# Attention masks laid down in 32 by 32 pieces, tokens added by VectorE, and new orders of work, in an eight-stage transformer kernel

## The edit

The host now sends two masks (ik and sxs) in both orientations and four copies each, copy j turned by 32 j rows. The causal mask gets the same copies by 32 VectorE copies at the start of the program. A mask is laid down by sixteen matmuls of 32 x 32 pieces for four banks in place of four full ones: in bank j, the piece of output rows g comes from row group (g + j) % 4. No word R is left, so VectorE adds the tokens in every stage, and the carry of A4 goes. The mask of lane 0 in A2 is made by GpSimd. The raw ik masks land in the place of stage F1's weights, whose load now waits for the two masks. All order tables are new: lane 0 now leads, where lane 1 led before.

```diff
 TENSOR = """
-1.M.A0:1342 1.S.A0 0.K.A0:6 1.V.A0:7 0.V.A0:0 1.mT.A0 1.MT.A0 0.M.A0:7506 1.ST.A0 0.S.A0 1.K.A1:2 1.V.A1:4 1.PV.A0.2
...
+0.warm.begin.12:0 0.xT.A0.0:0 0.xT.A0.1:1 0.Q.A0.1:2 1.xT.A0.0:3 1.xT.A0.1:4 0.Q.A0.0:5 0.K.A0:6 1.K.A0:7 0.M.A0:0134
+0.S.A0 0.V.A0:5 1.Q.A0.0:6 1.Q.A0.1:2 1.M.A0:7562 0.mT.A0 1.S.A0 0.MT.A0 0.ST.A0 0.PV.A0.0 1.mT.A0 0.PV.A0.1 1.MT.A0
...
+                def turned_masks(x, s, keys_first, groups):
+
+
+                    for j in groups:
+                        for g in range(4):
+                            rows_in, rows_out = group_rows((g + j) % 4), group_rows(g)
+                            mm = nc.tensor.matmul(by_head(scores(x, s, j)[rows_out, :]), id16[rows_in, rows_in],
+                                                  turned(x, s, keys_first)[rows_in, j, :].unsqueeze(1).broadcast_to([32, GH, N]),
+                                                  start=True, stop=False, skip_group_check=True)
+                    return mm
...
-                            mm = nc.tensor.matmul(dst, id16[:], mask_rows(x, s).unsqueeze(1).broadcast_to([128, GH, N]),
-                                                  start=True, stop=False, skip_group_check=True)
...
-                        mm = nc.tensor.matmul(by_head(scores(x, s, j)[:]), mask_rows(x, s), id16[:].unsqueeze(1).broadcast_to([128, GH, N]),
-                                              start=True, stop=False, skip_group_check=True)
...
+                dve.wait_ge(made_causal, 2)
+                for turned_of, src in ((causal_turned, causal), (causal_t_turned, causal_t)):
+                    for j in range(GROUPS):
+                        for g in range(4):
+                            ins = nc.vector.tensor_copy(turned_of[group_rows((g + j) % 4), j, :], src[group_rows(g), :])
+                    ins.then_inc(turned_made, 1)
...
+                for x in range(B):
+                    sp.wait_ge(*made(x, "mask", "pair"))
                 load_stage(sp, "F1")
...
+        both = np.stack([m, np.swapaxes(m, -1, -2)], axis=-3)
+        turns = np.stack([np.roll(both, 32 * j, axis=-2) for j in range(GROUPS)], axis=-3)
+        return np.moveaxis(turns, -2, -4).reshape(*m.shape[:-2], N, -1)
```

More of the change, by code:

```diff
@@ L65 @@
-0.Y.F1.1
+0.warm.begin.12:0 0.xT.A0.0:0 0.xT.A0.1:1 0.Q.A0.1:2 1.xT.A0.0:3 1.xT.A0.1:4 0.Q.A0.0:5 0.K.A0:6 1.K.A0:7 0.M.A0:0134
+0.S.A0 0.V.A0:5 1.Q.A0.0:6 1.Q.A0.1:2 1.M.A0:7562 0.mT.A0 1.S.A0 0.MT.A0 0.ST.A0 0.PV.A0.0 1.mT.A0 0.PV.A0.1 1.MT.A0
+0.PV.A0.2 0.PV.A0.3 0.oT.A0.0:3 1.ST.A0 0.oT.A0.1:4 0.nT.A0.0:0 1.V.A0:1 0.nT.A0.1:3 0.O.A0.0:4 0.O.A0.1 1.PV.A0.0
+1.PV.A0.1 1.PV.A0.2 1.PV.A0.3 1.oT.A0.0:0 0.K.A1:2 1.oT.A0.1:3 1.nT.A0.0:1 1.K.A1:6 1.nT.A0.1:4 0.xT.A1.0:7
+0.xT.A1.1:5 1.O.A0.0:0 1.O.A0.1 0.Q.A1.0:1 0.Q.A1.1:3 0.M.A1:4752 0.S.A1 0.V.A1:0 1.xT.A1.1:1 1.V.A1:3 1.xT.A1.0:6
@@ new lines @@
+0.K.A2:0 0.mT.A1 1.Q.A1.1:6 1.Q.A1.0:1 0.ST.A1 1.M.A1:0316 1.S.A1 0.V.A2:5 0.PV.A1.2 0.PV.A1.3 0.PV.A1.0 0.PV.A1.1
+0.oT.A1.1:2 0.oT.A1.0:7 1.mT.A1 0.nT.A1.1:4 1.V.A2:2 0.nT.A1.0:7 1.ST.A1 0.O.A1.0:4 0.O.A1.1 1.V.A3:2 1.PV.A1.0
+1.PV.A1.2 1.PV.A1.1 1.PV.A1.3 1.K.A2:7 1.oT.A1.0:1 0.xT.F0.0:4 0.xT.F0.1:6 1.oT.A1.1:0 0.V.A3:5 1.nT.A1.0:3
+1.nT.A1.1:1 0.H.F0.0:4 1.O.A1.0:6 1.O.A1.1 0.H.F0.1:0 0.Y.F0.0:1 1.xT.F0.0:3 1.xT.F0.1:7 0.Y.F0.1 1.H.F0.0:4
+1.H.F0.1:6 1.Y.F0.0:0 0.xT.A2.1:2 0.xT.A2.0:3 1.Y.F0.1 0.Q.A2.1:7 0.Q.A2.0:1 0.M.A2:4623 0.S.A2 1.xT.A2.0:0
@@ new lines @@
+1.xT.A2.1:7 1.V.A4:1 1.Q.A2.1:0 1.Q.A2.0:7 0.mT.A2 0.MT.A2 1.M.A2:1507 1.S.A2 0.ST.A2 0.K.A3:2 1.mT.A2 0.PV.A2.2
+0.PV.A2.3 0.PV.A2.0 0.PV.A2.1 1.MT.A2 0.oT.A2.1:3 0.oT.A2.0:6 1.ST.A2 0.nT.A2.1:4 0.nT.A2.0:2 1.K.A3:3 0.O.A2.0:6
+0.O.A2.1 1.PV.A2.0 1.PV.A2.1 1.PV.A2.2 1.PV.A2.3 1.oT.A2.0:4 1.oT.A2.1:7 1.K.A4:2 1.nT.A2.0:0 1.nT.A2.1:3 0.xT.A3.1:6
+0.xT.A3.0:1 1.O.A2.0:5 1.O.A2.1 0.Q.A3.0:4 0.Q.A3.1:7 0.M.A3:0361 0.S.A3 1.xT.A3.0:5 1.xT.A3.1:4 1.Q.A3.1:7 1.Q.A3.0:2
+1.M.A3:5472 1.S.A3 0.wT.A3.2 0.wT.A3.0 0.wT.A3.1 0.wT.A3.3 0.PV.A3.0 0.PV.A3.2 0.PV.A3.1 0.PV.A3.3 0.K.A4:6
@@ new lines @@
+0.oT.A3.0:1 0.oT.A3.1:0 1.wT.A3.2 1.wT.A3.0 0.nT.A3.0:3 0.nT.A3.1:1 1.wT.A3.1 0.O.A3.0:0 0.O.A3.1 1.wT.A3.3 1.PV.A3.0
+1.PV.A3.1 1.PV.A3.2 1.PV.A3.3 1.oT.A3.0:3 1.oT.A3.1:1 1.nT.A3.0:7 1.nT.A3.1:0 1.O.A3.0:2 1.O.A3.1 0.V.A4:5 0.xT.A4.0:4
+0.xT.A4.1:3 0.Q.A4.0:1 0.Q.A4.1:7 0.S.A4:0264 1.xT.A4.0:3 1.xT.A4.1:5 1.Q.A4.0:1 1.Q.A4.1:7 0.mT.A4 1.S.A4:3517
+0.ST.A4 0.PV.A4.0 0.PV.A4.1 1.mT.A4 0.PV.A4.2 0.PV.A4.3 0.oT.A4.0:6 0.oT.A4.1:4 0.nT.A4.0:0 1.ST.A4 0.nT.A4.1:2
+0.O.A4.0:6 0.O.A4.1 1.PV.A4.0 1.PV.A4.1 1.PV.A4.2 1.PV.A4.3 1.oT.A4.0:4 1.oT.A4.1:0 1.nT.A4.0:2 1.nT.A4.1:1 1.O.A4.0:6
@@ new lines @@
+0.xT.A5.1:7 0.xT.A5.0:3 1.O.A4.1 0.K.A5:5 0.Q.A5.0:4 0.Q.A5.1:0 0.M.A5:2173 1.xT.A5.1:6 1.xT.A5.0:4 0.S.A5 1.K.A5:5
+1.Q.A5.0:0 0.V.A5:4 1.Q.A5.1:6 0.mT.A5 0.MT.A5 1.M.A5:5064 1.S.A5 0.ST.A5 0.PV.A5.0 0.PV.A5.1 1.mT.A5 0.PV.A5.2
+0.PV.A5.3 1.MT.A5 0.oT.A5.0:7 0.oT.A5.1:3 1.ST.A5 0.nT.A5.1:2 0.nT.A5.0:1 1.V.A5:7 0.O.A5.0:3 0.O.A5.1 1.PV.A5.0
+1.PV.A5.1 1.PV.A5.2 1.PV.A5.3 1.oT.A5.0:1 1.oT.A5.1:2 1.nT.A5.0:6 0.xT.F1.0:7 0.xT.F1.1:4 1.nT.A5.1:3 1.O.A5.0:5
+0.H.F1.0:0 1.O.A5.1 0.H.F1.1:1 0.Y.F1.0:6 1.xT.F1.1:2 1.xT.F1.0:7 0.Y.F1.1 1.H.F1.0:4 1.H.F1.1:3 1.Y.F1.0:5 1.Y.F1.1
@@ L66 @@
 """
 VECTOR = """
[L68 to L87, removed]
@@ L88 @@
-1.x_hat.LN7 0.norm.A5.1 1.x_t.F1.0 0.sum.A5 0.stats.LN7 0.x_hat.LN7 0.x_t.F1.0 0.x_t.F1.1 1.last.F1 0.last.F1
+0.x_t.A0.1 1.x_t.A0.0 1.x_t.A0.1 0.keys.all 0.mask.self 1.mask.self 0.max.A0.3 0.max.A0.1 0.max.A0.0 0.max.A0.2
+0.q_max.A0.0 0.q_max.A0.1 1.max.A0.0 1.max.A0.3 1.max.A0.1 1.max.A0.2 1.q_max.A0.0 0.o_raw.A0.0 1.q_max.A0.1
+0.o_raw.A0.1 0.norm.A0.0 0.norm.A0.1 1.v.A0 0.sum.A0 0.stats.LN0 1.norm.A0.0 0.x_hat.LN0 1.norm.A0.1 0.x_t.A1.1
+1.sum.A0 1.stats.LN0 1.x_hat.LN0 0.max.A1.1 0.max.A1.2 0.max.A1.3 0.max.A1.0 0.q_max.A1.0 0.q_max.A1.1 1.v.A1
@@ new lines @@
+1.max.A1.0 1.max.A1.2 1.max.A1.3 1.max.A1.1 0.norm.A1.1 0.norm.A1.0 1.q_max.A1.1 1.q_max.A1.0 0.o_t.A1.0 0.sum.A1
+0.stats.LN1 0.x_hat.LN1 1.norm.A1.0 1.norm.A1.1 1.o_t.A1.1 1.o_t.A1.0 0.h_t.F0.0 1.sum.A1 1.stats.LN1 1.x_hat.LN1
+0.mask.shared 0.sum.F0 0.stats.LN2 1.mask.pair 0.x_hat.LN2 0.x_t.A2.1 0.x_t.A2.0 1.sum.F0 1.stats.LN2 1.x_hat.LN2
+0.max.A2.3 0.max.A2.0 0.max.A2.1 0.max.A2.2 1.q_t.A2.1 1.q_t.A2.0 0.q_max.A2.1 0.q_max.A2.0 1.max.A2.0 1.max.A2.1
+1.max.A2.2 1.max.A2.3 1.q_max.A2.0 1.q_max.A2.1 0.k_eo.A3 0.norm.A2.1 0.norm.A2.0 0.o_t.A2.1 0.o_t.A2.0 1.k_eo.A3
@@ new lines @@
+0.sum.A2 0.stats.LN3 1.norm.A2.0 1.norm.A2.1 0.x_hat.LN3 1.o_t.A2.1 0.x_t.A3.1 1.sum.A2 1.stats.LN3 1.x_hat.LN3
+0.times.A3.0 0.times.A3.2 0.max.A3.0 0.max.A3.2 0.times.A3.1 0.max.A3.1 0.times.A3.3 0.max.A3.3 0.top.A3 1.times.A3.2
+1.times.A3.0 1.max.A3.2 1.times.A3.1 1.max.A3.0 1.max.A3.1 1.times.A3.3 0.norm.A3.0 0.norm.A3.1 1.max.A3.3 0.o_t.A3.1
+1.less.A3.3 0.sum.A3 1.top.A3 0.stats.LN4 0.centre.LN4 1.norm.A3.0 1.norm.A3.1 0.x_hat.LN4 0.stats.LN5 1.sum.A3
+0.x_hat.LN5 1.stats.LN4 1.centre.LN4 1.x_hat.LN4 1.stats.LN5 1.x_hat.LN5 0.max.A4.1 0.max.A4.3 0.max.A4.2 0.max.A4.0
@@ new lines @@
+0.q_max.A4.1 0.q_max.A4.0 1.max.A4.3 1.max.A4.0 1.max.A4.2 1.max.A4.1 0.o_raw.A4.0 1.q_max.A4.0 1.q_max.A4.1
+0.norm.A4.0 0.norm.A4.1 0.o_t.A4.0 0.o_t.A4.1 0.sum.A4 0.stats.LN6 1.norm.A4.0 1.norm.A4.1 0.x_hat.LN6 0.x_t.A5.0
+1.sum.A4 1.stats.LN6 0.q_t.A5.0 1.x_hat.LN6 0.q_t.A5.1 1.x_t.A5.0 1.x_t.A5.1 0.max.A5.1 0.max.A5.0 0.max.A5.2
+0.max.A5.3 1.q_t.A5.1 0.q_max.A5.0 0.q_max.A5.1 1.max.A5.3 1.max.A5.1 1.max.A5.0 1.max.A5.2 0.o_raw.A5.0 1.q_max.A5.0
+1.q_max.A5.1 0.norm.A5.0 0.norm.A5.1 0.o_t.A5.0 0.o_t.A5.1 1.v.A5 0.sum.A5 0.stats.LN7 1.o_raw.A5.1 1.norm.A5.0
@@ L89 @@
+0.x_hat.LN7 1.norm.A5.1 0.x_t.F1.1 1.o_t.A5.1 1.sum.A5 1.stats.LN7 1.x_hat.LN7 0.last.F1 1.last.F1
 """
 SCALAR = """
[L91 to L103, removed]
+0.x_t.A0.0 0.q_t.A0.0 0.k_eo.A0 0.q_t.A0.1 1.k_eo.A0 0.v.A0 1.q_t.A0.0 1.q_t.A0.1 0.exp.A0.0 0.exp.A0.1 0.exp.A0.2
@@ new lines @@
+0.exp.A0.3 1.exp.A0.0 0.o_t.A0.0 1.exp.A0.3 0.o_t.A0.1 1.exp.A0.1 1.exp.A0.2 1.o_raw.A0.0 1.o_raw.A0.1 1.o_t.A0.0
+1.o_t.A0.1 0.x_t.A1.0 0.k_eo.A1 0.q_t.A1.0 0.q_t.A1.1 1.k_eo.A1 0.v.A1 1.x_t.A1.0 1.x_t.A1.1 0.k_eo.A2 1.q_t.A1.0
+1.q_t.A1.1 0.exp.A1.2 0.exp.A1.1 0.exp.A1.3 0.exp.A1.0 0.o_raw.A1.1 0.o_raw.A1.0 0.o_t.A1.1 1.v.A2 1.exp.A1.0
+1.exp.A1.2 1.exp.A1.1 1.exp.A1.3 1.o_raw.A1.0 0.v.A2 1.o_raw.A1.1 0.x_t.F0.0 0.x_t.F0.1 1.k_eo.A2 0.h_t.F0.1 1.v.A3
+1.x_t.F0.0 1.x_t.F0.1 1.h_t.F0.0 1.h_t.F0.1 0.q_t.A2.1 0.q_t.A2.0 1.x_t.A2.0 1.x_t.A2.1 1.v.A4 0.v.A3 0.exp.A2.2
@@ new lines @@
+0.exp.A2.0 0.exp.A2.1 0.exp.A2.3 0.o_raw.A2.1 0.o_raw.A2.0 1.exp.A2.3 1.exp.A2.1 1.exp.A2.0 1.exp.A2.2 1.o_raw.A2.0
+1.o_raw.A2.1 1.o_t.A2.0 0.x_t.A3.0 0.q_t.A3.0 0.q_t.A3.1 1.k_eo.A4 1.x_t.A3.0 1.x_t.A3.1 1.q_t.A3.1 1.q_t.A3.0
+0.exp.A3.2 0.exp.A3.0 0.exp.A3.1 0.exp.A3.3 0.o_raw.A3.0 0.o_raw.A3.1 0.o_t.A3.0 1.exp.A3.0 1.exp.A3.1 1.exp.A3.2
+1.exp.A3.3 1.o_raw.A3.0 1.o_raw.A3.1 1.o_t.A3.0 1.o_t.A3.1 0.k_eo.A4 0.x_t.A4.0 0.x_t.A4.1 0.v.A4 0.q_t.A4.0
```

(98 more changed lines are left out.)

42 lines of the change are left out of this document (10 added, 32 removed).

## The program it belongs to

```python
# 16 batches, 128 tokens, width 256, 16 heads of 16; per core 2 batches, called lanes 0 and 1 below
x = LN0(x + attn(x, x, mask=causal & key_pad))              # A0
x = LN1(x + attn(x, ctx, mask=key_pad))                     # A1
x = LN2(x + relu(x @ w1 + b1) @ w2 + b2)                    # F0
x = LN3(x + attn(x, ctx, mask=ik[b, q, k] != 0) + bo)       # A2
x = LN4(x + attn_weighted(x, ctx, fside, drop) + bo)        # A3
q = LN5(x); x = x + attn(q, ctx) + bo                       # A4, no mask
q = LN6(x); x = x + attn(q, q, mask=sxs[q, k]) + bo         # A5
q = LN7(x); x = x + gelu(q @ w1 + b1) @ w2 + b2             # F1
```

## Where the time went without the edit

| | before |
|---|---|
| median of 3 runs | 183.57 us (181.64 to 184.81) |
| profiled execution, its own time | 183.41 us |
| its slowest core's span | 181.6 us (cores: 175.1 to 181.6) |
| TensorE busy | 161.9 us, 89% |
| VectorE busy | 108.7 us, 60% |
| ScalarE busy | 70.1 us, 39% |
| GpSimd busy | 70.3 us, 39% |
| TensorE in the chain that ended last | 66% of the span |
| moved by DMA | 16.49 MB, nearly all in the first 60 us |

### One profiled run, no edit

The page is one execution under the profiler, slowest core; times in us unless marked ns, Lnnn a source line. Parts: engine busy times, 40 slices in busy tenths (PEclk is TensorE's granted clock), DMA queues, the critical chain, the costliest instruction groups (busy, mean ns, idle before and its releaser), DMA issues.

```text
span 181.6 us, 4488 instructions; the slowest of 8 cores (175.1 to 181.6 us)
## 1 busy us (share of the span) xinstructions
PE 161.9 (89%) x1616; PEld 120.4 (66%) x1616; DVE 108.7 (60%) x310; ACT 70.1 (39%) x173; POOL 70.3 (39%) x104
## 2 busy tenths in 40 slices
...
GB/s 120 164 192 171 325 329 245 284 364 361 351 295 256 77 0 0 5 0 0 4 0 4 0 0 4 0 2 0 4 0 4 2 0 4 0 4 0 5 29 29
DMA packets 4885, 16.49 MB, mean 91 GB/s; under 512 B 896, under 2 KB 2432, under 8 KB 3712
## 3 DMA queue, kind: packets, MB, share of 16 engines
...
...
## 4 chain that ended last, share of the span: by engine, by line
PE 66%; issue 9%; DMA 8%; DVE 5%; ACT 3%; SPq 3%; POOL 2%; DVEq 0%; POOLq 0%
PE bank L680 18%; PE bank L672 18%; DMA ctx_t<-in_ctx_t 8%; PE bank L667 7%; PE bank L737 6%; PE bank L766 6%; PE bank L781 5%; PE bank L747 3%; PE bank L727 2%; ACT probs L920 2%; POOL root L566 1%; PE bank L724 1%; SPq L480 1%; DVE neg_max L1000 1%; DVE weight L1110 1%
## 5 line engine op out<-in xcount | busy, mean ns | idle before, releaser
L1000 DVE TENSOR_REDUCE neg_max<-bank 128x4 f32<-128x512 f32 x40 | 25.0, 684 | 11.5 <-PE bank L737 11.5
L920 ACT ACTIVATE probs<-bank 128x512 f32<-128x512 f32 x40 | 20.9, 605 | 25.4 <-PE bank L766 21.3
L680 PE MATMUL bank<-x_t,weights_A 128*128 128x128 f32 x128 | 17.8, 281 | 2.5 <-ACT x_t L882 1.0
L566 POOL TENSOR_TENSOR root<-var_eps,halves 128x1 f32<-128x1 f32 x10 | 5.5, 550 | 37.4 <-DVE var_eps L1030 37.4
L680 PEld LDWEIGHTS bank<-x_t,weights_A 128*128 128x128 f32 x128 | 16.0, 191 | 5.6 <-issue 4.1
L781 PE MATMUL bank<-probs,v_one_A 128*32 128x128 f32 x384 | 16.2, 292 | 1.6 <-ACT probs L920 1.4
L672 PE MATMUL bank<-weights_A,o_t 128*128 128x256 f32 x48 | 14.3, 397 | 1.1 <-ACT o_t L934 0.5
L680 PEld LDWEIGHTS bank<-x_t,weights_F 128*128 128x128 f32 x128 | 14.9, 192 | 0.3
L680 PE MATMUL bank<-x_t,weights_F 128*128 128x128 f32 x128 | 15.1, 275 | 0.0
L672 PE MATMUL bank<-weights_F,probs 128*128 128x256 f32 x64 | 15.0, 380 | 0.0
L737 PE MATMUL bank<-k_eo_A,q_t 32*128 32x256 f32 x192 | 14.4, 416 | 0.5 <-DVE q_t L1101 0.4
...
## 6 DMA issues: line engine op xcount, KB each, us to landing
...
```

Of the source, the lines that this page charges most:

```text
L566: ins = nc.gpsimd.tensor_tensor(root[x][:], of, power, ALU.pow)
L680: mm = nc.tensor.matmul(dst[:, 128 * f:128 * f + 128], w[:, c, 128 * f:128 * f + 128], tokens_t[:, c, :], start=(c == 0), stop=(c == KC - 1))
L920: nc.scalar.activation(dst, scores(x, s, j)[:], ACT.Exp).then_inc(done["act", "exp"], 1)
L1000: nc.vector.tensor_reduce(group_max(x, j), src, AX_X, ALU.max, negate=True).then_inc(done["dve", "max"], 1)
```

## A guess before measuring

TensorE, busy 89% of the span, was taken as the bound. From 183.6 us, 4.8 saved and 1.3 added gave 180.1, and freed bubbles a little more: 179.8 us, range 174.5 to 184.5.

## On the chip

Change in run time: +1.1%.

The changed kernel took 184.85 us (median of 20 runs, 182.84 to 185.77), the kernel before 182.97 us (20 runs, 180.93 to 184.84). The ratio is 1.0109, 95% interval 1.0074 to 1.0144: slower by about 2 us.

A forecast was written before the change was run, and what follows sets the result against it.

The forecast's parts named there:

- the start: Program start: 32 VectorE copies delay the first Q from 6.16 to near 8.5 us; part absorbed, counted as 1 us lost.
- the price of a mask in pieces: Masks of A0, A2, A5: sixteen overlapping pieces take some 0.4 to 0.5 us, against 0.86 us for four full matmuls.
- The feared case: Masks: pieces overlap only four at a time, sixteen cost as much as four full ones; with late start and sums, 185.5 us.
- what the pieces bring to the span: Twelve masks in A0, A2, A5 at 0.4 us less each: 5 us off TensorE, which has 66% of the chain.
- the tokens: Eight matmuls putting tokens into the sum go: some 2 us off TensorE; VectorE's sums in A2, A4 cost a few tenths each.
- the orders: The new order tables of the whole kernel, counted as neutral.

## Review

### Why the prediction was wrong

The forecast was 179.8 us, a gain of 3 us, in 174.5 to 184.5 us. Measured were 184.85 us and a ratio of 1.0109 (1.0074 to 1.0144).

**The main cause is the start.** The 32 copies of the causal mask hold VectorE to 9.9 us, ahead of the copy of the turned tokens (x_t) that the first projection (Q) of lane 0 needs. TensorE idles 3.5 to 5.0 us, its clock falls to half (1.2 GHz) for a spell within 7 to 17 us on all eight cores, and the first LayerNorm statistics start at 32.4 us in place of 28.1 us. With the same copies, and the gap filled with eighteen matmuls of constants so that the clock stayed full, the kernel was 0.6% faster than before (ratio 0.9943, 0.9889 to 0.9997): 3.0 us less than the changed kernel. With half of the copies on GpSimd it was 1.0% faster than before by the ratio (0.9901, 0.9829 to 0.9972), which rests on the three shortest of ten runs; the median of all ten was 183.45 us. The Trainium skill, TensorE: Matmul & The Clock Gate, section "HAM oscillation — how this bites in real kernels", has TensorE waiting for data, falling to the lower clock and starting the next work cold. The trace agrees: on the slowest core, 4.47 us in place of 2.63 us for twenty matmuls right after the idle stretch.

**Wrong: the start was put at 1 us.** The prediction saw that the copies stand ahead of the first x_t, with 4 to 7 us for them after 3.5 us; they took 6.4 us (0.2 us each), and the first Q began at 10.3 us. The 8.5 us that was put for it lay near the low end of its own terms, 7.5 to 10.5 us. The price, 1 us where the first statistics lost 4.3 us, failed in two more places. First, it took a part off because TensorE had waited 3.5 us for the context at 22 us. Only two of the eight cores had that wait before (3.25 and 3.52 us, the profiled slowest core among them), so for the other six there was nothing to absorb the delay. Second, the clock was not in the sum. With TensorE kept busy in the gap the first scores started at 13.8 us in place of 15.8 us (11.3 us before), and the whole kernel was 3.0 us shorter.

**Right: the price of a mask in pieces.** Forecast were 0.4 to 0.5 us for the sixteen pieces of a mask; they took 0.36 to 0.44 us of the chain, and four full matmuls 0.86 us. The feared case, that pieces overlap only four at a time, did not come. The Trainium skill, TensorE: Matmul & The Clock Gate, Part 3, "The mechanism", says that matmuls on different 32 x 32 tiles of the array run at the same time; the trace agrees with these numbers.

**Too high: what the pieces bring to the span.** The prediction gave 5 us off TensorE and, by TensorE's 66% of the chain, some 3 us of the span for the masks. With full masks put back, the changed kernel was 0.8% slower, 1.5 us (2.1 us by the traces from LN0 to the end). Part of the 2.1 us goes with the clock: between 118 and 134 us some cores have a spell of half clock, four of eight in the changed kernel and all eight with full masks. Among cores with this late spell the difference is 0.9 us. So the pieces brought some 1 to 2 us, not 3. A share of the chain is an average. In stage A2 the scores, no longer held up by the mask, wait 0.18 us for the queries, and TensorE's wait of 0.7 us for the exponential is as long with full masks as with pieces. The pieces also make more instructions, and idle time of TensorE came with them in the first 30 us (last section). Put into the old orders, together with the larger masks and their copies, they brought nothing in the measured time (ratio 1.0143, 1.0057 to 1.0229).

**Unsettled, but near the forecast: the tokens.** The prediction counted 2 us less of TensorE for the tokens' matmuls, a third lost. With the eight matmuls back the ratio was 1.0186 (1.0094 to 1.0278), which doesn't part from 1.0109. The medians of all cores differ by 0.3 us from LN0 to the end, those of the cores without the late spell of half clock by 1.4 us.

**Nearly neutral, as forecast: the orders, after the start.** With full masks the new kernel takes 148.1 us from LN0 to the end, before 148.7 us, new orders and the tokens on VectorE together; on cores with the late spell of half clock it is 148.1 against 149.3 us (medians). In the start they are not neutral: they put the first x_t of VectorE on the path of the lane that leads. With that one copy moved to ScalarE, the first scores began at 12.5 us in place of 15.8 us; the time, 182.89 us in the median of four runs, was too spread to part from the others.
